# A list scheduler with other stage times and other ranks, in a two-layer graph attention kernel

### Which function is being tuned?

```python
def _L0_gnn_ref(x1, x2, v, adj):
    q = x1.reshape(n, HEAD_SIZE, -1).transpose(1, 0, 2) * SCALE
    k = x2.reshape(n, HEAD_SIZE, -1).transpose(1, 0, 2)
    vv = v.reshape(n, HEAD_SIZE, -1).transpose(1, 0, 2)
    scores = jnp.einsum('hnd,hmd->hnm', q, k)
    scores = jnp.where(adj > 0, scores, NEG_FILL)
    attn = jax.nn.softmax(scores, axis=-1)
    out = jnp.einsum('hnm,hmd->hnd', attn, vv)
    return out.transpose(1, 0, 2).reshape(n, -1)

def _L1_gnn_ref(x, adj, W_w, W_b, a):
    h = (x @ W_w.T + W_b).reshape(Bn, H, D)
    s_src = jnp.einsum('bhd,d->bh', h, a_src)
    s_dst = jnp.einsum('bhd,d->bh', h, a_dst)
    e = jax.nn.leaky_relu(s_src[:, None, :] + s_dst[None, :, :], negative_slope=0.2)
    e = jnp.where(adj[:, :, None] == 0, jnp.float32(-1000000000.0), e)
    attn = jax.nn.softmax(e, axis=1)
    h_prime = jnp.einsum('ijh,jhd->ihd', attn, h).reshape(Bn, H * D)
    return jax.nn.elu(h_prime)

x = _layernorm(x + _L0_gnn_ref(x, L0_gnn_x2, L0_gnn_v, adj), axis=-1)
x = _layernorm(x + _L1_gnn_ref(x, adj, L1_gnn_W_w, L1_gnn_W_b, L1_gnn_a), axis=-1)
```

### Which lines change?

Two constants of the dealing change, the table of ranks is another one, and some of the assumed times in `all_stages` change. The stages, what they wait for and the instructions that each of them issues stay as they are; the instructions of an engine come in another order. `some_sels`, which counted for a batch how often a chunk belongs to a tile, is gone: the assumed times of "queries" and "sums" go by chunks (m).

```diff
--- before.py
+++ after.py
@@ -59,19 +59,18 @@
 TURN_ON = 7
 
 
-AHEAD = 1.19
-
-
-FORESIGHT = 0.154
+AHEAD = 1.5
+
+
+FORESIGHT = 0.1
 
 
 V_FIRST = 15
 
 
-LATER = {("diagonal", 1): -10.0, ("gather", 0): 1.0, ("scan", 0): -10.0, ("score", 0): -0.5, ("sums", 0): 2.5, ("weigh", 0): 18.9,
-         ("weigh", 1): 0.0, "copy_norm": 6.0, "copy_w": -5.0, "count": 20.0, "evac": 5.0, "filled": 1.0, "flags": -5.0, "half": -1.0,
-         "left_1": 0.5, "norm": 1.1, "normed": 10.0, "prefix": 0.0, "prod": 2.0, "queries": 6.0, "refine": 1.0, "rows": 20.3,
-         "select": -2.0, "sign": -5.0, "spread": -5.0, "sum_w": 20.0, "turn_norm": 1.5, "turn_pens": -15.0}
+LATER = {"rows": 20.0, ("weigh", 0): 20.0, ("sums", 0): 2.0, ("fill", 0): 2.0, "flags": -20.0, "evac": 5.0, ("diagonal", 0): 5.0,
+         "norm": 5.0, "shift": -1.0, ("gather", 0): -1.0, "queries": -0.5, "turn_pens": -20.0, "emit": 5.0, "refine": 5.0, "mean_v": 5.0,
+         "move_big": -20.0, "move": 5.0}
 
 
 def halved(g):
@@ -364,9 +363,6 @@
         _, g, i = where[b]
         return ("prod" if halved(g) else "score", 0, g, i // 2 * 2)
 
-    def some_sels(layer, turn, c0, m):
-        return sum(len(plan.sel_of[layer][plan.qs[layer][turn] + c0 + j]) for j in range(m))
-
     def last_sums(layer, k):
         return ("sums",) + [w for w in where if w[0] == layer and k in plan.ended_in(*w)][0]
 
@@ -377,7 +373,7 @@
             put("SP", 0.5, rank, ("load", k), ("sign", k - 2) if k >= 2 else None, lag=5.0)
             put("ACT", 2.5, rank - 0.2, ("sign", k), ("load", k), last_rows(k - 2) if k >= 2 else None)
             for p in range(parts_of[k]):
-                time = (2.95 if big else 0.75 if parts_of[k] == 4 else 1.22) + (0.0 if paired(g) or p < parts_of[k] - 1 else 2.7 if big else 0.85 if KEEP[g] == 16 else 1.4)
+                time = (3.0 if big else 0.66 if parts_of[k] == 4 else 1.25) + (2.5 if big else 0.0 if paired(g) else (0.8 if KEEP[g] == 16 else 1.2) if p == parts_of[k] - 1 else 0.0)
                 kept_free = g and not big and p == (0 if paired(g) else parts_of[k] - 1)
                 put("DVE", time, rank, ("rows", k, p, parts_of[k]), ("sign", k), ("pack", g - 1) if kept_free else None, ("check", g - 1 - (g - 1 == BIG_GROUP)) if kept_free else None)
         put("ACT", 0.4, rank - 0.2, ("count", g), ("sign", k0 + n - 1))
@@ -386,12 +382,12 @@
         put("DVE", 0.35, rank, ("place", g), ("prefix", g), ("count", g))
         put("DVE", 0.4 if g == BIG_GROUP else 1.25 if paired(g) else 0.8, rank, ("pack", g), ("place", g), last_rows(k0 + n - 1))
         if g != BIG_GROUP:
-            put("ACT", 0.22 * n + 0.25, rank - 0.1, ("check", g), last_rows(k0 + n - 1))
+            put("ACT", 0.4 * n + (0.35 if paired(g) else 0.2), rank - 0.1, ("check", g), last_rows(k0 + n - 1))
         for k, i, c, m in plan.pieces[g]:
             put("ACT", 0.14 * m + 0.1, rank - 0.2, ("far", k, i, c, m), ("place", g), ("select",) + piece(i - 2) if i >= 2 else None)
-            put("DVE", 0.045 * m + 0.15, rank, ("select", k, i, c, m), ("far", k, i, c, m))
+            put("DVE", 0.045 * m + 0.1, rank, ("select", k, i, c, m), ("far", k, i, c, m))
         put("PE", 0.75, rank, ("move", g), ("pack", g), o.last["select"])
-        put("DVE", 0.85 if g == BIG_GROUP else 2.0, rank, ("find", g), ("move", g), ("flags", g - 2) if g >= 2 else None)
+        put("DVE", 0.7 if g == BIG_GROUP else 2.2 if paired(g) else 2.0, rank, ("find", g), ("move", g), ("flags", g - 2) if g >= 2 else None)
         put("POOL", 1.2, rank, ("flags", g), ("find", g), last_pens("turn_pens", g - 2) if g >= 2 else None)
         for i in range(len(plan.pen_turns[g])):
             put("PE", 0.3, rank, ("turn_pens", g, i), ("flags", g), holds="pt")
@@ -423,7 +419,7 @@
             put("POOL", 0.6 * m, rank - 0.5, ("left_1", g), ("x", g), ("queries", g - 2, len(plan.batches[0, g - 2]) - 1) if g >= 2 else None)
             put("POOL", 0.6 * m, rank - 0.5, ("left_2", g), ("left_1", g))
             for i, (c0, m) in enumerate(plan.batches[0, g]):
-                put("PE", 0.45 * some_sels(0, g, c0, m), rank, ("queries", g, i), ("left_2", g), ("move", g), scored(b0 + i - 2) if b0 + i >= 2 else None)
+                put("PE", 0.48 * m, rank, ("queries", g, i), ("left_2", g), ("move", g), scored(b0 + i - 2) if b0 + i >= 2 else None)
             for i in range(0, nb, 2):
                 some = plan.batches[0, g][i:i + 2]
                 c = some[-1][0] + some[-1][1]
@@ -431,8 +427,8 @@
                 if halved(g):
                     n_c = sum(m for _, m in some)
                     put("DVE", 0.34 * n_c, rank, ("prod", 0, g, i), ("queries", g, i + len(some) - 1), ("gather", 0, plan.q0[g] + c - 1), o.last.get("half"))
-                    put("POOL", 0.34 * n_c + 0.08, rank, ("half", 0, g, i), ("prod", 0, g, i), halved_pairs[-2] if len(halved_pairs) >= 2 else None, ("find_big", BIG_CHUNKS - 1))
-                    put("DVE", 0.14 * n_c + 0.11, rank, ("score", 0, g, i), ("half", 0, g, i), sums_by)
+                    put("POOL", 0.29 * n_c + 0.05 * len(some), rank, ("half", 0, g, i), ("prod", 0, g, i), halved_pairs[-2] if len(halved_pairs) >= 2 else None, ("find_big", BIG_CHUNKS - 1))
+                    put("DVE", 0.135 * n_c + 0.08, rank, ("score", 0, g, i), ("half", 0, g, i), sums_by)
                     halved_pairs.append(("score", 0, g, i))
                 else:
                     put("DVE", 0.65 * sum(m for _, m in some) + 0.03, rank, ("score", 0, g, i), ("queries", g, i + len(some) - 1), ("gather", 0, plan.q0[g] + c - 1), sums_by)
@@ -459,7 +455,7 @@
                 put("ACT", 0.38, rank - 0.5, ("diagonal", layer, k), ("filled", g), (("norm" if before < NK + 1 else "norm_a"), (before - 1) % NK) if before >= 1 else None)
                 free = ("norm" if before < NK else "norm_a", before % NK) if before >= 0 else None
                 put("PE", 0.6, rank - 0.2, ("fill", layer, k), ("diagonal", layer, k), ("copy_mean", layer), free)
-            put("PE", 0.52 * some_sels(layer, turn, c0, m), rank - 0.1, ("sums", layer, turn, i), ("weigh", layer, turn, i), turned(layer, plan.qs[layer][turn] + c0 + m - 1), *[("fill", layer, k) for k in firsts])
+            put("PE", (0.62 if layer else 0.52) * m, rank - 0.1, ("sums", layer, turn, i), ("weigh", layer, turn, i), turned(layer, plan.qs[layer][turn] + c0 + m - 1), *[("fill", layer, k) for k in firsts])
 
     def tile_stages(layer, k, rank):
         end = last_sums(layer, k)
```

### What did one profiled run look like?

The page is one execution under the profiler, slowest core; times in us unless marked ns, Lnnn a source line. Parts: engine busy times, 40 slices in busy tenths (PEclk is TensorE's granted clock), DMA queues, the critical chain, the costliest instruction groups (busy, mean ns, idle before and its releaser), DMA issues. The chain is left out here.

```text
span 368.8 us, 5192 instructions
## 1 busy us (share of the span) xinstructions
PE 231.9 (63%) x1282; PEld 163.2 (44%) x1282; DVE 267.0 (72%) x760; ACT 173.4 (47%) x473; POOL 220.8 (60%) x354
## 2 busy tenths in 40 slices
PE   0096486655965688868995997304327586568770
PEld 0084354433743466545663664203215364436440
DVE  2998798799898989989962768684036558375882
ACT  4532787464547576766254155000020328354575
POOL 8544776647867767887778422676747675645000
PEclk9998698856898889999899799755856978958896
DMA  7958738675977825545544001343424353514011
GB/s 289 390 129 314 245 116 290 256 228 136 379 234 200 320 102 171 152 144 140 160 120 121 16 19 39 83 111 100 108 76 106 90 135 108 142 47 125 28 33 62
DMA packets 23710, 55.90 MB, mean 152 GB/s; under 512 B 6267, under 2 KB 14587, under 8 KB 21627
## 3 DMA queue, kind: packets, MB, share of 16 engines
q0 software_dynamic: 9392, 29.74, 28.7%
q1 hardware_dynamic: 14283, 25.77, 19.8%
HBM read 51.17 MB, written 4.33 MB: 150 GB/s over the span
## 5 line engine op out<-in xcount | busy, mean ns | idle before, releaser
L1206 POOL DMA_INDIRECT e_ring<-table,e_col_i x73 | 69.8, 957 | 38.2 <-issue 21.1
L1206 POOL DMA_INDIRECT e_ring<-in_kv,e_col_i x73 | 71.6, 981 | 27.7 <-issue 19.5
L1604 PE MATMUL e_po<-e_weighted,e_sel_edges 128*128 128x264 f32 x178 | 52.5, 436 | 5.9 <-DVE e_weighted L1923 3.5
L1312 ACT ACTIVATE e_search<-e_search 128x2048 bf16<-128x2048 int32 x16 | 39.9, 2492 | 13.4 <-DMA e_search<-in_adj 7.1
L1604 PEld LDWEIGHTS e_po<-e_weighted,e_sel_edges 128*128 128x128 f32 x178 | 36.0, 215 | 14.6 <-DVE e_weighted L1923 5.9
L1591 PE MATMUL e_po<-e_mean_row,e_diagonal 128*128 128x264 f32 x64 | 22.6, 439 | 26.9 <-DVE e_y L1650 21.8
L1552 PE MATMUL e_pq<-e_left,e_sel_rows 128*128 128x256 bf16 x164 | 36.7, 320 | 0.0
L1348 ACT ACTIVATE e_diagonal<-e_ident,e_filled 128x128 f32<-128x128 f32 x32 | 12.7, 401 | 48.5 <-DVE e_y L1650 25.1
L1552 PE MATMUL e_pq<-e_xres,e_sel_rows 128*128 128x256 bf16 x82 | 26.5, 323 | 12.1 <-DVE e_prod L1820 7.6
L1648 DVE RECIPROCAL e_rden<-e_po 128x8 f32<-128x8 f32 x32 | 6.5, 205 | 36.2 <-remote 17.9
L1604 PE MATMUL e_po<-e_left,e_search 128*128 128x264 f32 x92 | 29.5, 480 | 3.1 <-DVE e_left L1923 3.1
(11 more groups left out here) (240 smaller groups left out, 594.4 us busy)
## 6 DMA issues: line engine op xcount, KB each, us to landing
e_search<-in_adj SPq DMA_DIRECT2D x16, 1024.0 KB
table<-e_hx SPq DMA_DIRECT2D x16, 136.0 KB
e_ring<-in_kv SPq DMA_DIRECT2D x1, 2112.0 KB, 13.3
out<-e_prod SPq DMA_DIRECT2D x16, 128.0 KB
e_ring<-in_kv,e_col_i POOLq DMA_INDIRECT x73
e_ring<-table,e_col_i POOLq DMA_INDIRECT x73
e_xres<-in_x SPq DMA_DIRECT2D x2, 384.0 KB, 10.8
e_xres<-in_x SPq DMA_DIRECT2D x1, 512.0 KB, 5.9
```

What stands on the lines that cost most here:

```text
L1206: nc.gpsimd.indirect_dma_start(out=rings[layer][:, q % RING[layer], :], out_offset=None, in_=kv if layer == 0 else table, in_offset=bass.I ...
L1312: nc.scalar.activation(val_signs[:, k % 2, :], adj_tile[:, k % 2, :], ACT.Sign, accum_out=signs[:, k:k + 1]).then_inc(s("sgn_ready"), 1)
L1604: last = nc.tensor.matmul(po[n % 2][:, 0:CV], selection(layer, u, 1)[:, 0, :], weighted[plan.weighed_into(b)][:, j * CV:(j + 1) * CV], sta ...
```

### How long did it take before?

| | |
|---|---|
| median of 3 executions | 377.96 us (373.37 to 378.70) |
| the profiled execution: its own time | 370.5 us |
| the profiled execution: span, mean granted clock | 368.8 us, 0.829 |
| VectorE (DVE) busy | 267.0 us, 72% |
| TensorE matmuls (PE) busy | 231.9 us, 63% |
| GpSimd (POOL) busy | 220.8 us, 60% |
| ScalarE (ACT) busy | 173.4 us, 47% |

### Faster or slower?

Change in run time: +2.0%.

The changed kernel is slower by 2.0%: ratio 1.0195 with a 95% interval of 1.0145 to 1.0245, which leaves open whether it is more or less than 2%. The median is 382.47 us over ten runs against 377.11 us over ten of the kernel before, only 1.4% apart. Every ratio here compares the means of fast executions alone, without the profiled one and without those over 1.5% above the fastest of their kernel; here these means are 382.06 and 374.78 us.

The account below looks back on a forecast made before the run. The prediction took VectorE to bound the first 225.84 us, with 42.4 us idle, and expected little change in the second layer; a fifth more idle time gave 377.96 + 8.5 = 386.5, say 386 us, range 375 to 398.

Parts of the forecast that it names:

- slower by over 2%: Whole kernel: the forecast's class for a time more than 2% above the kernel before, chance 0.48.
- the one within 2%: Whole kernel: the forecast's class for a time within 2% of the kernel before, chance 0.42.
- Only idle time can move: Whole kernel: no instruction is added, removed or resized, so only idle time moves; 8.5 us added, nearly all early.
- the first part: First 225.84 us: edge lists, first layer's attention and normalisations; VectorE bounds it, busy 183.46 us, idle 42.4 us.
- A fifth of the first part's 42.4 us of VectorE idle time: First 225.84 us: estimated extra idle time, 42.4 / 5 = 8.5 us, added to 377.96 us.
- the big tile's search, charged 7.5 us too much: Big tile's three operations on 128 elements: take 11.2 us; list before charges 14.5, new one 22.0, 7.5 us longer.
- Lists taken earlier: Edge lists pulled 0.31 of a group further ahead, costing score and weighting work VectorE could do; no separate size.

### Why the time came out as forecast, and the mechanism did not

The prediction gave 386 us, in a range of 375 to 398, and slower by over 2% as the likeliest class. The median came out at 382.47 us and the ratio at 1.95% slower, right at the border between that class and the one within 2%. That the size came out near is luck, since the path to it was another. Point by point:

- **Only idle time can move, and nearly all of it in the first part.** This held. VectorE is busy for 265.5 us instead of 267.0. The last store of the first layer is 8.2 us late in the profiled execution, and behind it both kernels take the same, 139.3 and 139.4 us.
- **A fifth of the first part's 42.4 us of VectorE idle time is added, 8.5 us.** The size was near, the interval of the measured ratio being worth 5.5 to 9.2 us. Up to the last store VectorE stands idle for 48.6 us instead of 42.4, 6.2 us more; the rest of the 8.2 us is work of the second layer, nine more operations of its "choose" above all, that it now does before that store (189.0 us busy instead of 187.0). The fifth itself was a guess, and no row bore it.
- **The cause was to be the assumed times, above all the big tile's search, charged 7.5 us too much.** This is the step that failed. The slots (the list of edges) of the big tile are ready 3.4 us late in the changed kernel, but those of group 5, the sixth of the seven groups, are 3.7 us early, and by 160 us VectorE has been busy as long as before, 136.5 us against 136.7. The new times do cost something by themselves: put alone into the kernel before, they took 383.73 us, 1.7% more, with the slots of group 2, the next behind the big tile, late by 8.5 us. That this comes from the big tile was argued and not shown, and in the whole change the delay does not last.
- **Lists taken earlier were to cost score and weighting work that VectorE could do instead.** This was not the loss of the whole change either. By 160 us the changed kernel had ended as many matmuls of the sums as the kernel before, 90, and with all of the change left in place but for the rank of one move, the time is that of the kernel before. Put alone into the kernel before, the two constants that pull the lists ahead took 396.06 us, with 76 of these matmuls ended by 160 us; whether lists taken early are what costs there was not tried.
- **What the prediction passed over is the entry `"move": 5.0` in the new table.** The late move of group 5 that came of it is the main cause of the measured outcome, as far as the runs show. The move brings a group's slots into place; it takes TensorE 0.7 us, and all gathers of the group hang on it. Of the stages that are ready, the one with the lowest rank goes first, and the rank of the move is the group's number less `AHEAD`, plus the table's entry. In the kernel before that is 5 - 1.19 = 3.81 for group 5, ahead of the queries of group 4 (4 + 6 = 10) and the sums of group 3 (3 - 0.1 + 2.5 = 5.4). In the changed one it is 5 - 1.5 + 5 = 8.5, behind those queries (4 - 0.5 = 3.5) and sums (3 - 0.1 + 2 = 4.9). What is taken off for the chain behind each stage (`FORESIGHT` times its length) hardly differs between them, since by the list the chains that hang on these stages are of like length, 142 to 158 us. The list's own plan has the delay already: slots at 151.4 and move at 168.6 us, against 149.4 us for both in the plan of the kernel before. So with its slots ready at 154.57 us the move started at 170.30, behind 15 us of other matmuls; the group's gathers began 10.8 us later than before, and VectorE did 3.2 us less between 160 and 200 us. The entry alone does not delay the move: with the new ranks put alone into the kernel before, at rank 5 - 1.19 + 5 = 8.81, the move started 0.1 us after its slots. By the rule of the dealing it is delayed where other stages of lower rank are ready on TensorE.

The main evidence that this decision carries the loss is the changed kernel with the table's entry for that one move at 0: it took 377.18 us beside 379.64 for the kernel before, ratio 0.9975 with an interval of 0.9926 to 1.0024. The kernel before with that one move dealt behind a later stage points the same way: 386.84 us beside 375.65, ratio 1.0366 (1.0264 to 1.0467). The lower mean granted clock of the changed kernel (0.794 against 0.829 in the profiled executions) does not explain the time by itself: with that entry at 0 two executions at 0.785 and 0.783 took 376.41 and 375.33 us, less than any of the changed kernel, whose fastest took 378.53 us at 0.794. The one trace of that variant, of an execution of 381.09 us, shows only half of the effect on the first layer: from the ready slots of group 5 to the last store it took 76.8 us, against 83.0 in the changed kernel and 71.2 before. How much a delay costs stays open: twice the delay in the kernel before cost 3.2%, not more. That the order with the early move is a fast one for another reason is not excluded either, as all that is dealt behind the move changes with it and most other orders were slower. Open too is why the new ranks, put alone into the kernel before and with the move at once, still cost 1.4%, and why the two constants alone cost 4.7%.

The Trainium skill's page "Perfetto Trace Analysis" advises, under "Optimization Strategy", to find the gaps on the engine that one is optimizing for and to determine what blocks it. The trace agrees as to where to look: VectorE's busy time in 160 to 200 us falls from 30.27 to 27.11 us. The stage behind that, the move, has no gap before it on its own engine: TensorE was busy for 14.96 of the 15.73 us. The same page says under "Sequencer Loop" that an engine's sequencer reads its instructions one after the other and pushes them into the engine's queue; the trace agrees, as the ready move started only when all that had been dealt ahead of it had started.

### What carries over to other kernels?

In a kernel whose engines run fixed orders, look early at the short stage on a shared engine that releases the longest chain on other engines, and compare when its inputs are ready with when it is issued: here a busy engine hid a delay of 15.7 us from the list of waits. When a table of priorities changes, work out the order of the few competing stages around such a stage by hand, entry by entry, before judging the accuracy of the assumed times. The parts of a change to such a table don't add up: here the ranks, the assumed times and the two constants cost 1.4, 1.7 and 4.7% alone and 2.0% together, so undoing one decision in the whole told more about the whole than one part alone did.

### What was not expected of the hardware?

The changed kernel and its variant with one rank more (the early move) have the same order up to the move of group 5, yet in their profiled executions the slots of group 5 came 5.0 us apart (154.57 and 159.60 us). The granted clock of TensorE differed there, 0.88 against 0.75 in the stretch from 120 to 160 us. Whether the clock is the cause was not tried; in any case marks of two executions a few microseconds apart should be compared from a common event and not from the start.
